# A graph-attention layer: one head product of 512 columns per unit, and block one-hots added down to one column for the ranks

### Which function is being tuned?

```python
h = relu(layernorm(x))
q = h @ Wq + bq; k = h @ Wk + bk; v = h @ Wv + bv
eh = edge_attr @ We + be
attn_in = concat([q[src], k[dst], eh], axis=-1)          # E x 384
hmid = leaky_relu(attn_in @ A1 + b1, 0.2)                # E x 128
scores = leaky_relu(hmid @ A2 + b2, 0.2)                 # E x 8 heads
w = softmax(scores.mean(axis=-1), axis=0)                # over all edges
out = segment_sum(w[:, None] * v[dst], src)              # N x 128
x = x + (gamma * norm(h @ Wn + bn + out) + beta)
```

### What was edited?

The heads of a unit become one product with 512 moving columns into one strip of 32 partitions of PSUM, where there were four products of 128 columns into four strips; a batch's four units go to the four strips. The raised heads are 512 columns wide (and the second LeakyReLU is done in place), and the sums take four products per batch and a score copy per batch. The heads get a PSUM bank of their own, for which the turned edge features have one bank instead of two in the scoring loop (the turn of a half waits for the copy of the half before); the wait of the one-hot for the raised heads is gone. In the ranks, DVE adds the two columns of block one-hots that were left (`fours`) to one (`eights`), so that each matrix takes one product. Scores outside of the loop go as before.

```diff
         def batch_heads(pe, o, i, k):
 
             pe.wait_ge(o.mid_ready, i * o.units + k + 1)
-            for n in range(k // BATCH * BATCH, k + 1):
-                last = heads(pe, o, i, n)
+            first = k // BATCH * BATCH
+            if past_unit(o, i, first - 1):
+                pe.wait_ge(o.raised_ready, batch_at(o, i, k))
+            for n in range(first, k + 1):
+                m = n - first
+                last = pe.matmul(o.ps_s[m * COLS:(m + 1) * COLS, :], a2_at[:, 0, :],
+                                 o.mid[:, n % o.mid.shape[1], :, :].rearrange("p c e -> p (c e)"), start=True, stop=True,
+                                 skip_group_check=True)
             return last
+
+        def batch_sums(pe, o, i, k):
+
+            at = k // BATCH * BATCH * UNIT
+            pe.wait_ge(o.kept_ready, batch_at(o, i, k) + 1)
+            for c in range(UNIT):
+                last = pe.matmul(o.ps_sum[:, P + at + c * BATCH:P + at + (c + 1) * BATCH], o.kept[:, c * P:(c + 1) * P],
+                                 same_edge[:, 0:BATCH], start=False, stop=True, skip_group_check=True)
+            return last
+
+        def take_batch(dve, o, i, k):
+
+            n, at = batch_size(o, i, k), k // BATCH * BATCH * UNIT
+            return nc.vector.tensor_copy(score[:, bass.ds(i * (o.units * UNIT) + (o.first * UNIT + at), n * UNIT)].rearrange("p (m c) -> p m c", c=UNIT),
+                                         o.ps_sum[:, P + at:P + at + BATCH * UNIT].rearrange("p (c m) -> p m c", m=BATCH)[:, 0:n, :])
...
             act.wait_ge(o.s_ready, heads_count(o, i, k))
             if past_unit(o, i, first - 1):
-                act.wait_ge(o.kept_ready, batch_at(o, i, k))
-            nc.scalar.activation(o.raised[:], o.ps_s[:, 0:P], ACT.Identity, bias=b2_at[:, 0:1]).then_inc(o.raised_ready, 1)
+                if o.inside:
+                    act.wait_ge(o.sum_made, sum_count(o, i, first - 1))
+                else:
+                    act.wait_ge(o.kept_ready, batch_at(o, i, k))
+            nc.scalar.activation(o.raised[:], o.ps_s[:, 0:o.raised.shape[1]], ACT.Identity, bias=b2_at[:, 0:1]).then_inc(o.raised_ready, 1)
 
         def keep_heads(dve, o, i, k):
 
             first = k // BATCH * BATCH
             dve.wait_ge(o.raised_ready, batch_at(o, i, k) + 1)
-            if past_unit(o, i, first - 1):
+            if not o.inside and past_unit(o, i, first - 1):
                 dve.wait_ge(o.sum_made, sum_count(o, i, first - 1))
             nc.vector.scalar_tensor_tensor(o.kept[:], o.raised[:], SLOPE, o.raised[:], ALU.mult, ALU.max).then_inc(o.kept_ready, 1)
...
             dve.wait_ge(o.sum_made, sum_count(o, i, units_left(o, i) - 1))
             if o.inside:
-                nc.vector.tensor_copy(score[:, at], o.ps_sum[:, P:P + w]).then_inc(o.scored, 1)
+                for k in range(0, units_left(o, i), BATCH):
+                    op = take_batch(dve, o, i, k)
+                op.then_inc(o.scored, 1)
...
             dve.wait_ge(o.lo_spread, spread_count(o, i, k))
-            if o.inside and past_unit(o, i, k - 2) and ended(o, i, k - 2):
-                dve.wait_ge(o.raised_ready, batch_at(o, *ended(o, i, k - 2)) + 1)
...
-            share = tmp("share", [P, SEG, PER])
+            raised0 = tmp("raised0", [P, UNIT * P])
+            share = raised0[:].rearrange("p (g j) -> p g j", j=PER)
             edges = tmp("edges", [P, UNROLL, PER, P])
             mixed = tmp("mixed", [P, 2, PER, P])
             hot = tmp("hot", [P, 2, PER, NBK], BF16)
             twos = tmp("twos", [P, HALF, NBK], BF16)
-            fours = tmp("fours", [P, 2, 2, NBK], BF16)
+            fours = tmp("fours", [P, 2, NBK], BF16)
+            eights = tmp("eights", [P, 2, NBK], BF16)
...
-            ps_e = psum("ps_e", [P, 2, HALF, P])
+            ps_e = psum("ps_e", [P, HALF, P])
...
-            ps_s0 = ps_ls[:, 2 * P:]
+            ps_s0 = psum("ps_s0", [P, 512])
...
-                       raised=tmp("raised0", [P, P]), kept=tmp("kept0", [P, P]),
+                       raised=raised0, kept=raised0,
                        ps_lo=ps_ls[:, 0:2 * P].bitcast(BF16).rearrange("p (a c e) -> p a c e", a=1, c=UNIT),
-                       ps_z=psum("ps_z0", [P, 1, UNIT, P]), ps_s=ps_s0, ps_sum=ps_s0,
+                       ps_z=psum("ps_z0", [P, 1, UNIT, P]), ps_s=ps_s0, ps_sum=ps_ls[:, 2 * P:],
...
+            def turned_bank(s, b):
+
+                return ps_ls[:].rearrange("p (k e) -> p k e", k=HALF) if b and before_scores(s) else ps_e
...
+                        if before_scores(s):
+                            if at_least(s, 1):
+                                pe.wait_ge(feats_ready, s * 2 + (b - 1))
+                        else:
+                            pe.wait_ge(feats_ready, s * 2 + b)
                         for k in range(HALF):
-                            last = pe.transpose(ps_e[:, b, k, :], edges[:, u, b * HALF + k, :], ident[:])
+                            last = pe.transpose(turned_bank(s, b)[:, k, :], edges[:, u, b * HALF + k, :], ident[:])
                         return last
 
                     def rank(s, u):
 
-                        pe.wait_ge(fours_ready, s + 1)
+                        pe.wait_ge(eights_ready, s + 1)
                         if at_least(s, 1):
                             pe.wait_ge(based, s)
-                        for j in range(2):
-                            pe.matmul(ps_rank[:, 0:NBK], before_b[:], fours[:, u % 2, j, :], start=(j == 0), stop=False,
-                                      skip_group_check=True)
-                        for j in range(2):
-                            last = pe.matmul(ps_rank[:, NBK:2 * NBK], ones_b[:].to_broadcast([P, P]), fours[:, u % 2, j, :], start=False,
-                                             stop=(j == 1), skip_group_check=True)
+                        pe.matmul(ps_rank[:, 0:NBK], before_b[:], eights[:, u % 2, :], start=True, stop=False, skip_group_check=True)
+                        last = pe.matmul(ps_rank[:, NBK:2 * NBK], ones_b[:].to_broadcast([P, P]), eights[:, u % 2, :], start=False, stop=True,
...
-                            sum_heads(pe, o, *ended(o, i, k - 2))
+                            batch_sums(pe, o, *ended(o, i, k - 2))
...
-                        pe.wait_ge(row_done, START * HALF)
...
-                        nc.scalar.activation(mixed[:, u % 2, HALF * b:HALF * (b + 1), :], ps_e[:, b, :, :], ACT.Copy).then_inc(feats_ready, 1)
+                        nc.scalar.activation(mixed[:, u % 2, HALF * b:HALF * (b + 1), :], turned_bank(s, b)[:, :, :], ACT.Copy).then_inc(feats_ready, 1)
...
-                        nc.vector.tensor_tensor(fours[:, u % 2, :, :], twos[:, 0:2, :], twos[:, 2:HALF, :], ALU.add).then_inc(fours_ready, 1)
+                        nc.vector.tensor_tensor(fours[:], twos[:, 0:2, :], twos[:, 2:HALF, :], ALU.add).then_inc(fours_ready, 1)
+                        dve.wait_ge(fours_ready, s + 1)
+                        nc.vector.tensor_tensor(eights[:, u % 2, :], fours[:, 0, :], fours[:, 1, :], ALU.add).then_inc(eights_ready, 1)
```

More of the change, by code:

```diff
@@ L919, in gnn_layer @@
             fours_ready = sem("fours_ready")
+            eights_ready = sem("eights_ready")
             full_ready = sem("full_ready")
@@ L978, in row_bank @@
                     return ps_row[:, k % 2, :, :]
-                return (o.ps_z[:, 0, :, :].rearrange("p c e -> p (c e)") if k == 2 else ps_ls[:]).rearrange("p (j f) -> p j f", j=2)
+                return (o.ps_z[:, 0, :, :].rearrange("p c e -> p (c e)") if k == 2 else ps_s0[:]).rearrange("p (j f) -> p j f", j=2)
             def early_at(s):
@@ L1285, in turn_half @@
                             pe.wait_ge(onehot_ready, s + 1)
-                        if at_least(s, 1):
-                            pe.wait_ge(feats_ready, s * 2 + (b - 1))
+                        if before_scores(s):
[3 more added lines that the diff above has]
+                            pe.wait_ge(feats_ready, s * 2 + b)
                         for k in range(HALF):
-                            last = pe.transpose(ps_e[:, b, k, :], edges[:, u, b * HALF + k, :], ident[:])
+                            last = pe.transpose(turned_bank(s, b)[:, k, :], edges[:, u, b * HALF + k, :], ident[:])
                         return last
                     def rank(s, u):
-                        pe.wait_ge(fours_ready, s + 1)
+                        pe.wait_ge(eights_ready, s + 1)
                         if at_least(s, 1):
                             pe.wait_ge(based, s)
-                        for j in range(2):
-                            pe.matmul(ps_rank[:, 0:NBK], before_b[:], fours[:, u % 2, j, :], start=(j == 0), stop=False,
-                                      skip_group_check=True)
-                        for j in range(2):
-                            last = pe.matmul(ps_rank[:, NBK:2 * NBK], ones_b[:].to_broadcast([P, P]), fours[:, u % 2, j, :], start=False,
```

(6 more changed lines are left out.)

### Where does the old version spend its time?

The page is one execution under the profiler, slowest core; times in us unless marked ns, Lnnn a source line. Parts: engine busy times, 40 slices in busy tenths (PEclk is TensorE's granted clock), DMA queues, the critical chain, the costliest instruction groups (busy, mean ns, idle before and its releaser), DMA issues. The chain is left out here.

```text
span 5459.2 us, 147533 instructions
## 1 busy us (share of the span) xinstructions
PE 4713.4 (86%) x37648; PEld 3852.2 (71%) x38041; DVE 4139.4 (76%) x11137; ACT 2759.6 (51%) x6463; POOL 3208.2 (59%) x3406
## 2 busy tenths in 40 slices
PE   7988887888888887888999898888888799888988
PEld 3877776666666666677777777766666577788888
DVE  7655555777777776777877877776777688899998
ACT  5433333444444444555555555554555433677777
POOL 3777777777777777777777777776666500000000
PEclk9999998999999999999999999999999899999999
DMA  6788857888888876777887787777777588999998
GB/s 209 187 256 251 255 183 229 263 263 263 265 262 263 245 208 206 228 237 236 242 241 237 238 243 238 240 239 218 213 220 217 179 216 219 256 260 259 264 264 235
DMA packets 1964923, 1289.45 MB, mean 236 GB/s; under 512 B 638970, under 2 KB 1857185, under 8 KB 1964700
## 3 DMA queue, kind: packets, MB, share of 16 engines
q1 hardware_dynamic: 1780245, 838.11, 59.0%
q0 software_dynamic: 154752, 435.99, 21.6%
q10 hardware_dynamic: 29704, 12.84, 0.8%
HBM read 716.22 MB, written 570.23 MB: 236 GB/s over the span
## 5 line engine op out<-in xcount | busy, mean ns | idle before, releaser
L1259 POOL DMA_INDIRECT slots<-rows,slot_i x3224 | 3116.3, 967 | 1092.4 <-issue 896.0
L1321 PE MATMUL ps_row<-win,mixed 128*128 128x256 f32 x5840 | 1476.7, 397 | 240.7 <-ACT rows L1410 238.9
L1321 PEld LDWEIGHTS ps_row<-win,mixed 128*128 128x128 f32 x5840 | 1074.1, 196 | 418.9 <-ACT rows L1410 296.2
L1410 ACT ACTIVATE rows<-ps_row 128x512 f32<-128x512 f32 x1460 | 883.5, 605 | 216.9 <-PE ps_row L1321 215.8
L820 ACT ACTIVATE low<-ps_z 128x512 f32<-128x512 f32 x882 | 532.8, 604 | 715.4 <-PE ps_z L752 520.9
L1407 ACT ACTIVATE rows<-lo_all 128x8 f32 (+1 forms) x403 | 87.0, 216 | 1306.4 <-DMA slots<-rows,slot_i 1293.8
L848 DVE TENSOR_TENSOR mid<-low,ps_z 128x512 f32<-128x512 f32 x882 | 601.8, 682 | 132.1 <-ACT low L820 98.8
L839 DVE TENSOR_SCALAR onehot<-ps_ls,part 128x512 bf16<-128x512 bf16 x686 | 330.0, 481 | 472.8 <-ACT raised L793 234.8
L752 PE MATMUL ps_z<-onehot,q_bits 128*128 128x512 bf16 x2253 | 637.4, 383 | 22.3 <-DVE onehot L839 1.7
L1289 PEld LDWEIGHTS ps_e<-ident,edges 128*128 128x128 f32 x3224 | 407.3, 143 | 289.3 <-issue 95.4
L1289 PE MATMUL ps_e<-ident,edges 128*128 128x128 f32 x3224 | 497.8, 278 | 131.3 <-ACT mixed L1399 55.5
(11 more groups left out here) (212 smaller groups left out, 7034.7 us busy)
## 6 DMA issues: line engine op xcount, KB each, us to landing
u_rows<-slots SPq DMA_DIRECT2D x1176, 258.0 KB, 3.4
edges<-edge_attr_dram SPq DMA_DIRECT2D x403, 256.0 KB
v_own<-slots SPq DMA_DIRECT2D x392, 258.0 KB, 3.8
q_bits<-qb_tab SPq DMA_DIRECT2D x882, 96.0 KB, 3.2
slots<-no_row SPq DMA_DIRECT2D x98, 528.0 KB
slots<-rows,slot_i POOLq DMA_INDIRECT x3224
early_v<-slots SPq DMA_DIRECT2D x196, 258.0 KB
slots<-no_row SPq DMA_DIRECT2D x98, 396.0 KB
```

The costliest lines, as they stand in the source:

```text
L1259: pool.indirect_dma_start(slots_tab[h], bass.IndirectOffsetOnAxis(slot_i[:, u, j:j + 1], 0), rows[:, u, j, :], None).then_inc(scattered[u] ...
L1321: last = pe.matmul(bank[:, j % 2, :], mixed[:, u % 2, j, :], win[:, u, :], start=True, stop=True)
L1410: nc.scalar.activation(rows[:, u, 2 * k:2 * k + 2, 0:2 * U0].rearrange("p j (a c) -> p j a c", a=2)[:, :, :, 0:D], row_bank(s, k).rearrang ...
```

### How long did it take before?

| what | value |
|---|---|
| time, median of 3 runs | 5452.63 us (5451.83 to 5453.02) |
| the profiled execution: its time, its span | 5460.95 us, 5459.2 us |
| busy share of the span: PE, DVE, ACT, POOL | 86%, 76%, 51%, 59% |
| POOL scatter (L1259) | 3224, 967 ns each |
| `raised` (L793), 3500 to 4250 us | 39, 364 ns each |
| `kept` (L801, 128 columns), 3500 to 4250 us | 39, 286 ns each |
| `fours` (L1548, 198 elements), 3500 to 4250 us | 63, 266 ns each |
| score copy (L809), 3500 to 4250 us | 20, 183 ns each |

### What did the forecast say?

GpSimd was taken to set the pace to about 3500 us, so only the last 64 or so groups could move. Terms summed to -0.2 us a batch, 8 us, over 39 batches: 5444 us predicted, between 5414 and 5463.

### Did it help?

Run time went up by 0.54%.

The changed kernel takes 5482.23 us (median of 8 runs, 5478.24 to 5488.93), the kernel before 5453.22 us beside it: a ratio of 1.0054, 95% interval 1.0043 to 1.0065. It is slower by 29 us, outside of the forecast range. The profiled execution's span is 5480.8 us against 5459.2 us, 21.6 us more; the profiled run of before lay 7.7 us above the median of its timed runs, which is about what parts 21.6 from 29.

What follows compares the result with a forecast made beforehand.

Steps and rivals of the forecast that it cites:

- only the last 66 or so groups can move the end: Whole loop: GpSimd sets the pace to about 3500 us; later, at most about 109 us can come back.
- The dropped wait of the one-hot for the raised heads: DVE, per four-unit batch: 76.5 us of waits go, but only about 0.7 us a batch leaves the chain.
- The wider LeakyReLU: DVE, ahead of the local-id copy: 512 columns instead of 128 give 0.4 us back, net -0.3 with the dropped wait.
- The sums: PE, batch end: four products for one, 0.35 to about 0.85 us, +0.5 us a batch.
- The ranks: PE rank products: lose half of 0.5 us a group, -0.4 us a batch.
- DVE's add and the second score copy: Extra add of 0.2 us a group and second score copy, half of them on the chain: +0.2 us a batch.
- The heads: PE head products: 16 already overlap in 1.08 us; four long ones should take about 1 us, -0.1 us a batch.
- PE's fewer instructions: PE in the last groups: issuing fewer instructions was to save 0.1 us a batch.
- The strongest way to slower: PE heads: four long products do not overlap, 2.7 us more a batch, 105 us in all, about 5550 us.

### Why was the prediction wrong?

The main cause of the 29 us is that the batch end of the scoring chain (every four units) got longer in the last 66 groups, the stretch of the loop where GpSimd's scatters do not set the pace. There the four sum products (1.01 us on PE where one took 0.35) cost 19.8 us, and the second LeakyReLU over 512 columns (0.69 us on DVE where 128 took 0.29) cost 16.8 us: with one sum product those groups took 789.3 instead of 809.1 us, with the narrow LeakyReLU 792.3, with both 773.7, and the whole kernel with both took 5440.9 us against 5482.2 (before: 5453). The two costs hold what they did to PE's clock: PE ran at 1.2 instead of 2.4 GHz for 47.8 us of those groups, for 37.5 before the change, and for 23.9 with both narrow.

The forecast had these two costs right, at 0.9 us a batch, 37 us for the 41 batches of the stretch, where 35.4 were measured. What failed are the gains: all other terms together were put at -1.1 us a batch, 45 us for 41 batches, and the kernel with both products narrow, which has all the rest of the change, took only 18.4 us less than the kernel before in those groups.

Point by point:

- That only the last 66 or so groups can move the end was right in the main. In the rest GpSimd issued 394 scatters in 500 us before and after, and a new wait of PE, 121 us in 800, for the one bank left for turned edge features changed the time by a ratio of 1.0004 (0.9995 to 1.0013) when that bank alone was taken from the kernel before. But 4.9 us of the profiled loss lie ahead of those groups and are not explained.
- The dropped wait of the one-hot for the raised heads was put at 0.7 us a batch. This is the step that failed most. DVE's next operation, the maximum for the first LeakyReLU, starts only 0.42 us earlier on the mean of 41 batches (1.34 to 0.92 us after the start of ACT's scaling of z). In 28 batches it starts 0.64 us earlier, nearly as forecast. In the other 13 DVE comes straight from a 0.68 us addition of edges, so that the wait had cost nothing, and the maximum starts 0.05 us later. The forecast took the chain of a batch where DVE waits for the mean of all.
- The wider LeakyReLU was put at 0.4 us a batch and measured 0.41, up to half of it by way of PE's clock. On the chain it delays the copy of local ids, for which PE waits, by 0.40 us (2.13 us after the start of ACT's scaling, 1.73 with the narrow one). Set against 0.42 it leaves nothing of the gain, where the forecast had -0.3 us: that copy started at 2.14 before the change, and PE's idle time before the products that need it is 66.6 us in the stretch where it was 65.8.
- The sums were put at +0.5 us and measured 19.8 / 41 = 0.48. This was right, and it is what is left unpaid; their 0.66 us on PE did not cost the whole, and the 0.48 hold a share of the clock.
- The ranks were put at -0.4 us a batch, with +0.2 for DVE's add and the second score copy. Put alone into the kernel before, the rank half gave 4.3 us in the stretch, 0.1 us a batch, in one profiled execution, and nothing in the timed runs (ratio 0.9999, 0.999 to 1.0008). That PE's shorter products ended in other waits is likely but not shown.
- The heads were put at -0.1 us and PE's fewer instructions at another -0.1. The heads took 1.06 us where they took 1.08; no gain from fewer instructions shows; no row stood behind that term.
- The strongest way to slower, that the four long products would not overlap, did not come: one after another their eight passes would take about 3.8 us (an estimate from eight passes of 256 columns in 1.89), and they took 1.06. The Trainium skill's page "TensorE: Matmul & The Clock Gate" (Packing small matmuls) has products into separate 32-column strips of the array run side by side; the trace agrees for both shapes, 16 short ones in 1.08 us and four long ones in 1.06.

The terms in the last 66 groups: dropped wait 41 x -0.42 = -17.2, LeakyReLU +16.8, sums +19.8, ranks -4.3, single bank for turned features +0.8, together +15.9 of the 17.0 us by which the stretch grew. That they add up so well is partly luck: the first is the shift of one start between two traces, for no run dropped the wait alone; the others are differences of single profiled executions, in which PE's clock moved along. The forecast had -8: some 12 us of the difference are the dropped wait, 8 the terms for the heads and the instructions, 4 the ranks with DVE's extra work. The optimistic terms were each a few tenths of a microsecond, and all erred to the same side. The forecast had no term for the clock, some 5 us of the stretch at most.

What stays open: the 4.9 us by which group 336, the first of the stretch, came later in the profiled run. Other kernels reached that group between 3535.5 and 3557.8 us, without order by what they changed, so one profile can't say whether the change has a part in it; four more adds per group on DVE did not move it (3541.7 us, before 3540.3).

### What carries over to other kernels?

When a product is made longer, follow its result: four head products became one at no gain, because they already ran side by side, and everything behind them (raise, LeakyReLU, sums) became four times as wide on a chain that engines wait for. A dropped wait is worth at most what the next operation's start moves, averaged over all its occurrences; the idle time that the profile puts down to it (76.5 us here, of which some 17 were won) mostly shows up again under another name. Price work by the place where it stands in its engine's list: 0.40 us between two steps of the chain cost 0.41 us a batch, while 1.09 us of adds elsewhere on the same engine cost 0.41 us a group. Look at PE's granted clock before such prices are taken as those of the operation: with the adds PE ran at 1.2 instead of 2.4 GHz for 78.5 us of the stretch, with the kernel before for 37.5, and its products, the same ones, took 18 us more.

### What was not expected of the hardware?

A float32 product with four moving columns is not a small one. The four sum products are eight passes, and their eight weight loads of 128 columns took 0.97 of the 1.01 us, one every 0.12 us. The one product with 16 moving columns, two passes, took 0.35. The Trainium skill's page "TensorE: Matmul & The Clock Gate" (LDWEIGHTS) puts a weight load at its number of columns over 1.2 in ns, 107 ns for 128 columns; the 121 ns from load to load here come near it.

Four more adds per group with both inputs in SBUF left GpSimd's scatters at 966 ns (967 before). The Trainium skill's page "SBUF — State Buffer" (Who interferes with whom) says of such adds that they contend with GpSimd's reads, but take only the read interface of the pair that the two engines share (marked there as inferred), and that a probe did not see them stall DMAs; the run agrees on the mean.
